# Second-layer queries interleaved with neighbouring stages, and the attention drain reordered around routing

**Trace summary.** One profiled execution on the slowest core, in us unless ns is written; L12 is line 12 of the kernel. 1 busy time (PEld: TensorE's weight loads), 2 busy tenths in 40 slices (PEclk: granted clock), 3 DMA queues, 4 the chain that ended last, 5 costly groups with the idle time before them and its releaser, 6 DMA issues.

```text
span 378.3 us, 6681 instructions
## 1 busy us (share of the span) xinstructions
PE 322.1 (85%) x2027; PEld 226.1 (60%) x2027; DVE 226.4 (60%) x697; ACT 178.6 (47%) x352; POOL 154.3 (41%) x218
## 2 busy tenths in 40 slices
PE   2985799899899986758999999998898899999910
PEld 2664546683344442337688788797776677777710
DVE  7459556559456757297488697886345634333524
ACT  2584536635355443424456656554154455555400
POOL 6479162400011216344001006427267777775670
PEclk9999689999999998956899999988559999999975
DMA  8789992000000000000000000101133233325034
GB/s 190 166 191 304 417 414 96 0 3 0 0 2 1 1 0 2 0 0 0 3 0 2 2 1 24 37 0 52 43 86 87 75 81 106 101 90 171 36 101 164
DMA packets 30797, 28.83 MB, mean 76 GB/s; under 512 B 8949, under 2 KB 27433, under 8 KB 30761
## 3 DMA queue, kind: packets, MB, share of 16 engines
q1 hardware_dynamic: 27643, 22.87, 20.9%
q0 software_dynamic: 2560, 5.28, 3.8%
q10 hardware_dynamic: 558, 0.25, 0.3%
HBM read 12.48 MB, written 15.91 MB: 75 GB/s over the span
## 4 chain that ended last, share of the span: by engine, by line
PE 53%; DVE 8%; issue 6%; ACT 4%; DMA 2%; POOL 1%; POOLq 0%; ACTq 0%; DVEq 0%; SPq 0%
PE bank L1176 7%; PE bank L1084 5%; PE bank L1179 5%; PE bank L1187 4%; PE bank L956 3%; PE bank L940 3%; PE bank L1064 3%; PE bank L1054 3%; PE bank L1191 2%; PE bank L1169 2%; DVE mx L1902 2%; PE bank L974 2%; PE bank L963 2%; PE bank L1049 2%; PE bank L763 1%
## 5 line engine op out<-in xcount | busy, mean ns | idle before, releaser
L706 POOL DMA_INDIRECT zd<-y_out,go_to x48 | 48.0, 1000 | 19.9 <-issue 14.1
L537 POOL TENSOR_SCALAR var_eps<-mom 128x4 f32<-128x4 f32 x16 | 3.7, 230 | 90.2 <-DVE mom L1577 90.1
L697 POOL DMA_INDIRECT xd<-xw,slot x32 | 32.1, 1003 | 14.4 <-issue 8.7
L1176 PE MATMUL bank<-xgT,f_now 128*128 128x128 f32 x192 | 33.3, 299 | 2.9 <-issue 2.9
L1398 ACT ACTIVATE hid<-bank,vcols 128x512 f32<-128x512 f32 x32 | 21.9, 689 | 27.3 <-PE bank L940 26.9
L1825 DVE TENSOR_TENSOR gh<-bank,hid 128x512 f32<-128x512 f32 x32 | 21.9, 688 | 20.5 <-ACT hid L1398 20.4
L1084 PE MATMUL bank<-v,room_a 128*128 128x18 f32 x256 | 33.7, 276 | 0.0
L1084 PEld LDWEIGHTS bank<-v,room_a 128*128 128x128 f32 x256 | 33.2, 210 | 0.0
L1902 DVE TENSOR_REDUCE mx<-bank 128x16 f32<-128x1232 f32 x16 | 23.0, 1437 | 16.7 <-PE bank L1054 16.7
L1176 PEld LDWEIGHTS bank<-xgT,f_now 128*128 128x128 f32 x192 | 26.8, 202 | 6.1 <-issue 3.9
L1459 ACT ACTIVATE room_c<-room_c 128x1232 f32<-128x1232 f32 x16 | 19.7, 1233 | 13.1 <-DVE room_c L1907 13.1
(11 more groups left out here) (259 smaller groups left out, 749.6 us busy)
## 6 DMA issues: line engine op xcount, KB each, us to landing
xd<-xw SPq DMA_DIRECT2D x2, 4680.0 KB, 22.4
xg<-xd SPq DMA_DIRECT2D x48, 65.0 KB, 1.9
zt<-zd SPq DMA_DIRECT2D x4, 512.0 KB, 4.3
f_w<-in_L_ffn_W SPq DMA_DIRECT2D x2, 768.0 KB, 7.5
x<-in_x SPq DMA_DIRECT2D x4, 256.0 KB, 5.6
out<-x SPq DMA_DIRECT2D x4, 256.0 KB, 2.3
we<-in_L_ffn_We SPq DMA_DIRECT2D x3, 256.0 KB
zd<-y_out,go_to POOLq DMA_INDIRECT x48, 2.5
```

The lines of the kernel that those rows point to most:

```text
L697: pool.indirect_dma_start(xd[r][:, :], bass.IndirectOffsetOnAxis(ap=slot[:, g, c:c + 1], axis=0), xw[:, g % 2, i, t, :], None, bounds_chec ...
L706: pool.indirect_dma_start(zd[:, :], bass.IndirectOffsetOnAxis(ap=go_to[:, p, i:i + 1], axis=0), y_out[:, p % RING, i, :], None, bounds_che ...
L1176: mm(to[:, P * i:P * (i + 1)], w[:, i, 0:P], xgT[:, p % 2, P * i:P * (i + 1)], start=True, stop=True, skip_group_check=True)
```

**Starting point.**

| what | value |
|---|---|
| time, median of 3 runs | 383.11 us (379.26 to 390.62) |
| profiled execution: its own time | 380.06 us |
| profiled execution: span | 378.3 us |
| TensorE (PE) busy | 322.1 us, 85% |
| VectorE (DVE) busy | 226.4 us, 60% |
| ScalarE (ACT) busy | 178.6 us, 47% |
| GpSimd (POOL) busy | 154.3 us, 41% |
| PE in the chain that ended last | 53% of the span |

**Computes.**

```python
x = x + _L0_xattn_ref(_layernorm(x), ctx_1024, mask, ...)      # one head
x = x + _L0_ffn_ref(_layernorm(x), ...)                        # encoder, 8 experts, top 2, decoder, layernorm
x = x + _L1_xattn_ref(_layernorm(x), ctx_1024, ctx_1024, ...)  # 16 heads of 8
x = x + _L1_ffn_ref(_layernorm(x), Wr, W1, W2, W3)             # 8 experts, top 2

# _L1_xattn_ref
query, key_, value = q @ Wq.T + bq, k @ Wk.T + bk, v @ Wv.T + bv
weights = softmax(qh @ kh.T / sqrt(8))
out = (weights @ vh) @ W0.T + b0
# _L1_ffn_ref
w, idx = top_k(xf @ Wr, 2); w = softmax(w)
h, g = xf @ W1[e], xf @ W3[e]
y = (silu(h) * g) @ W2[e]          # summed over the two experts with w
```

**Change tried.**

- The queries of group 0 are made inside the first-layer loop of group 3, in bank 7. Those of group 1 are made between the steps of group 3's spikes and decode, in bank 4. Those of groups 2 and 3 are made in rounds 3 and 6, in bank 6.
- Scores of sequence 0 are issued right after the last expert matmuls; round 1 follows the decode.
- On VectorE the second layernorm of groups 2 and 3 is spread over rounds 0 to 4; on GpSimd its steps are reordered.
- In the drain the weights and values of the last sequences come ahead of group 2's positions, and both hidden products of pair 0 are issued inside the drain. VectorE copies the first pair's weights ahead of the routing, and later copies weights two pairs ahead, after the gated product, where it copied them one ahead, before it.
- `RING` (output tiles) goes from 4 to 6, `XRING` (gathered row tiles) from 6 to 4.

The core of the diff:

```diff
-RING = 4
-XRING = 6
+RING = 6
+XRING = 4
...
@@ TensorE: first-layer loop
+            def queries1(g, bk):
+                pe.wait_ge(xnT_done, LN_C + g + 1)
+                mm(bank[bk][:], w1T[:, 0, :], xnT[:], start=True, stop=True).then_inc(q1_ps, 1)
...
+                    if g == G - 1 and e == 1:
+                        pe.wait_ge(dc_done, G - 2)
+                        ln_transpose(LN_C)
+                    if g == G - 1 and e == 4:
+                        queries1(0, 7)
                     if g and e == 6:
+                        if g == G - 1:
+                            pe.wait_ge(q1_done, 1)
                         decode(g - 1)
...
-            pe.wait_ge(gh_done, G * E)
-            q1(0, 3, 2)
-            experts0(G - 1, E - 2)
-            q1(1, 3, 2)
-            spikes(G - 1)
-            decode(G - 1)
-            q1(2, 3, 2)
...
+            pe.wait_ge(gh_done, G * E)
+            experts0(G - 1, E - 2)
+            pe.wait_ge(hide_done, 1)
+            pe.wait_ge(c_ones, 3)
+            pe.wait_ge(relu_done, G * E)
+            scores1(0)
+            pe.wait_ge(oS_done, G)
+            ln_transpose(LN_C + 1, 4)
+            spikes(G - 1)
+            queries1(1, 4)
+            decode(G - 1)
+            scores1(1)
+            pe.wait_ge(q1_done, 2)
+            pe.wait_ge(dc_done, G)
+            weights_T(0, 0)
+            last_weights_T(0, 0)
+            for b in range(2, 8):
+                attention1(b, {3: 2, 6: 3}.get(b))
...
@@ TensorE: drain
             L = B - 1
-            ln_transpose(LN_D + 2, 4)
-            heads_T(L - 2, (L - 2) % 4)
             weights_T(L, L % 4)
             pe.wait_ge(s1_shifted, 2 * B)
             last_weights_T(L, L % 4, 0)
+            heads_T(L - 2, (L - 2) % 4)
+            ln_transpose(LN_D + 2, 3)
+            values1(L - 1, (L - 1) % 4)
             project1(L - 2)
             logits1(2, 2, 0)
-            values1(L - 1, (L - 1) % 4)
+            values1(L, L % 4, 1)
+            rows_T(0)
+            heads_T(L - 1, (L - 1) % 4)
+            heads_T(L, L % 4, 3)
+            project1(L - 1)
+            pe.wait_ge(xgT_done, 1)
+            pe.wait_ge(w_done[0], 1)
+            pe.wait_ge(w_done[1], 1)
+            hidden_pair(0, W3_AT, bank[4], h3_ps)
+            project1(L, 3)
             pe.wait_ge(lg_done, G + 3)
             positions(2, 2, 0)
-            values1(L, L % 4, 1)
-            heads_T(L - 1, (L - 1) % 4)
-            project1(L - 1)
-            heads_T(L, L % 4, 3)
-            pe.wait_ge(pTb_done, B)
-            rows_T(0)
-            project1(L, 3)
-            pe.wait_ge(at1_done, B)
-            step(0)
+            rows_T(1)
+            hidden_pair(0, 0, bank[1], h1_ps)
...
@@ VectorE: second layernorm, rounds, drain, steps
-            ln_apply(LN_C, 0, 0)
+                    if g == G - 1 and e == 0:
+                        ln_apply(LN_C, 0, 0)
+            ln_apply(LN_C + 1, 1, 1)
             decoded_apply(G - 2)
-            decoded_gain(G - 2)
-            add2(G - 2)
-            ln_apply(LN_C + 1, 1, 1)
-            stats2_of(G - 2)
-            ln_apply(LN_C + 2, 2, 2)
-            decoded_moments(G - 1)
...
-            attention1(0, after_add=decoded_last)
-            attention1(1, after_add=lambda: ln_apply(LN_C + G - 1, G - 1, G - 1))
+            attention1(0, after_add=third_group)
+            attention1(1, after_add=third_rows)
+            attention1(2, after_add=lambda: add_decoded(G - 1))
+            attention1(3, after_add=lambda: stats2_of(G - 1, 1))
+            attention1(4, after_add=lambda: ln_apply(LN_C + G - 1, G - 1, G - 1))
...
-            def step(p, second=lambda: None):
-                if p + 1 < PAIRS:
-                    weights(p + 1)
-                second()
+            def step(p, extra=lambda: None):
                 gated(p)
                 targets(p)
+                if p + 2 < PAIRS:
+                    weights(p + 2)
+                extra()
...
             tables(0)
-            logits1_copy(2, 2, 0)
-            finish(L - 2)
-            choose1(2, 0)
-            choose1(2, 1)
-            normalize1(L - 1, (L - 1) % 4)
-            slots(2, 2, 0)
             dve.wait_ge(ld_f1, 16 * N_F1)
             weights(0)
+            normalize1(L - 1, (L - 1) % 4)
+            finish(L - 2)
+            logits1_copy(2, 2, 0)
+            choose1(2, 0)
             normalize1(L, L % 4, 1)
             finish(L - 1)
+            choose1(2, 1)
             finish(L, 3)
             ln_moments_of(LN_D + G - 1, 0, 0)
-            step(0)
-            ln_apply(LN_D + G - 1, G - 1, 0)
-            step(1, lambda: logits1_copy(G - 1, 5, 0))
-            choose1(G - 1, 0)
-            choose1(G - 1, 1)
-            step(2)
-            slots(G - 1, 6, 0)
-            step(3)
-            tables(1)
+            slots(2, 2, 0)
+            weights(1)
...
```

More of the change, by code:

```diff
@@ L657, in _ @@
                 add_bias(g - 1)
-                decoded_scale(g - 1)
                 if g >= 2:
                     ln_scale(LN_C + g - 2, g - 2)
+                decoded_scale(g - 1)
             pool.wait_ge(y_ps, G * E)
             for b in range(B - GH_SLOTS, B):
+                if b == B - GH_SLOTS + 4:
+                    ln_scale(LN_C + 2, 2)
+                    decoded_scale(G - 1)
+                    add_bias(G - 1)
                 key_block(b)
[L665 to L669, removed]
             pool.wait_ge(ld_bias, 16 * N_BIAS)
             for g in range(G):
+                if g == G - 1:
+                    ln_scale(LN_C + G - 1, G - 1)
                 pool.wait_ge(ln_applied, (LN_C + g + 1) * TPG)
@@ L1060, in weights_T @@
                 since(pe, pTa_done, b, 0)
-                if b in (7, 11, 15):
+                if b in (7, 11):
                     pe.wait_ge(xnT_done, LN_D + b // 4)
@@ L1118, in positions, with attention1 @@
                    incl[:].rearrange("p (e c) -> p e c", e=E)[:, :, KC - 1], start=True, stop=True).then_inc(pos_ps, 1)
-            def attention1(b, queries_mm=lambda: None, logits=None, routed=None):
+            def attention1(b, queries=None, logits=None, routed=None):
                 j = b % 4
                 scores1(b)
-                queries_mm()
+                if queries is not None:
+                    pe.wait_ge(at1_done, b - 2)
+                    ln_transpose(LN_C + queries, 6)
                 if logits is not None:
@@ L1133, in attention1 @@
                     weights_T(b - 1, j - 1)
+                if queries is not None:
+                    queries1(queries, 6)
                 if b >= 3:
                     project1(b - 3)
+                if queries is not None:
+                    pe.wait_ge(q1_done, queries + 1)
                 if logits is not None:
@@ L1204, in step @@
                 second()
-                if p == 0:
-                    pe.wait_ge(pTa_done, B)
                 if p < PAIRS:
@@ L1414, in sigmoid_dec, with query_rows_copy, queries_copy @@
                 fn(dc[:].rearrange("p t d -> p (t d)"), bank[7][:], ACT.Sigmoid).then_inc(dc_done, 1)
+            def query_rows_copy(g, bk):
+                ln_copy(LN_C + g, q1_ps if g else enc_ps, g or 2 * G, bk)
+            def queries_copy(g, bk):
+                act_e.wait_ge(q1_ps, g + 1)
+                fn(wideT[:, N * g:N * (g + 1)], bank[bk][:], ACT.Identity, bias=bqs[:, 1:2],
+                   scale=float(DH) ** -0.5).then_inc(q1_done, 1)
             for g in range(G):
@@ L1426, in _ @@
                         sigmoid_dec(g - 1)
[L1428 to L1434, removed]
+                    if g == G - 1 and e == 2:
+                        query_rows_copy(0, 7)
+                    if g == G - 1 and e == 5:
+                        queries_copy(0, 7)
             mixed(G - 1)
-            q1_copy(1, 3, 2)
+            query_rows_copy(1, 4)
             sigmoid_c2s(G - 1)
+            queries_copy(1, 4)
             sigmoid_dec(G - 1)
-            q1_copy(2, 3, 2)
             def weights_copy(b, j):
@@ L1472, in rows_apply, with attention1 @@
                        bias=shift[:, t:t + 1], scale=rstd[:, t:t + 1]).then_inc(ln_applied, 1)
-            def attention1(b, before=lambda: None, middle=lambda: None):
+            def attention1(b, before=lambda: None, middle=lambda: None, queries=None,
+                           after_exp=lambda: None):
                 j = b % 4
                 before()
+                if queries is not None:
+                    query_rows_copy(queries, 6)
                 if b >= 3:
@@ L1481, in attention1, with router_copy @@
                     weights_copy(b - 1, j - 1)
+                if queries is not None:
+                    queries_copy(queries, 6)
                 if b < B:
                     exp1(b, j)
+                after_exp()
                 if 1 <= b < B + 1:
                     last_weights_copy(b - 1, j - 1)
-            def router_copy(g):
```

(77 more changed lines are left out.)

**Predicted.** TensorE was taken to bound both changed stretches, though in the two transitions it waits on other engines at half clock. The terms 8 + 5 + 2 = 15 us off 383.1 gave 368 us, range 359 to 379.

**Effect.** The changed kernel takes 370.17 us (median; 382.88 us before), and the ratio of the times is 0.97 with a 95% interval of 0.9641 to 0.9759: 3% faster. The prediction was 368 us in a range of 359 to 379. The profiled execution took 369.07 us with a span of 367.3 us, 11.0 us less than before.

A forecast was written before the change was run, and what follows sets the result against it.

The forecast's parts named there:

- Transition: Between first-layer experts and round 4: scores 15 us earlier, less 8, plus half of 6, less 2; about 8 us gained.
- Spread of VectorE's work: First four rounds: spreading VectorE's layernorm work wins back half of the 6 us excess over settled rounds.
- Loop: First-layer loop of group 3: takes about 2 us of query work, subtracted from the gain.
- Chains in rounds 3 and 6: Rounds 3 and 6: two dependent query chains cost about 2 us each beyond what round 3 has now.
- Drain: Second transition: the 1.46 us routing wait goes and half of the half clock's 8 us cost; 5 us gained.
- Weights copied two pairs ahead: Expert pairs after the drain: gaps like the 1.22 us ahead of a pair go; about 2 us in three pairs.
- The way to the other side: Query copies stall group 3's loop and rounds 3, 6; drain's half clock stays; 381 or slightly above 383 us; slower 0.04.

The follow-up runs named there:

- VectorE's work left packed: Kernel with late scores, with VectorE's layernorm of group 3 put back into round 0 except the last apply; 376.25 us, ratio 0.9921.
- late scores: Changed kernel with sequence 0's scores back behind group 3's decode and VectorE's last group 2 layernorm steps ahead of round 0; 378.6 us, ratio 0.9878.

**Why the prediction was right.**

**The cause.** The kernel is 3% faster (370.17 us against 382.88 us) because the first transition, between the expert loop of the first layer and the attention rounds of the second, became shorter: from the last expert products in the loop to the scores of sequence 4 it took 48.44 us before and takes 34.82 us after. With the old drain put back the kernel still took 371.05 us (ratio 0.9774); with the new drain alone it took 381.04 us (ratio 1.0021). Within the transition the larger share is that three query chains no longer stand in the gap. Putting them back there made the way to the scores of sequence 14 8.5 us longer, and moving them with VectorE's work left packed made it 8.3 us shorter; 2.4 us of that was lost again in the loop. Spreading VectorE's layernorm of the last group over the rounds gave 3.2 to 3.4 us. These two shares are read from one profile of each kernel and hold the half clock that goes with the waits. Whole times do not settle them: with the queries back in the gap ten executions took 371.98 to 383.93 us, with them moved and late scores 372.84 to 382.72 us.

**Transition, forecast 8 us, measured 12.2 us at round 4 and 11.8 us at round 15.** The size was too low and one reason was wrong. The forecast counted 15 us for the first scores coming earlier and took off 8 us for what would then stand behind them. The first scores do come 15.3 us earlier (143.69 against 158.98), but for the rounds that is worth nothing. With the scores of sequence 0 put back behind the decode, round 4 came 33.56 us after the last loop products, and it comes 34.82 us after them in the changed kernel. (As a whole that kernel took longer, 372.84 and 378.37 us, with the loss behind the rounds; why stays open.) With early scores VectorE is the engine that TensorE waits for: the scores of sequences 2 and 3 wait 2.33 and 2.70 us for the subtraction, and VectorE is busy 5.00 of 5 us from 160 to 165 us. The right count takes the chains out of the gap. Each was a transpose, a copy by ScalarE, a product and another copy, with TensorE idle for 0.7 us at each first copy; the last also held up the first scores for 1.09 us. The first followed an idle of 2.50 us, which ended at 143.39 us, right after VectorE finished group 0's normalized rows (142.21 us and 1.08 us long); these now fall into the loop too.

That early scores give nothing is also not the whole story. In the changed kernel two of VectorE's layernorm applies between the early softmax rounds took 3.33 and 3.06 us; with late scores the same two took 1.11 and 2.06 us. These 3.2 us stand in the stretch that VectorE bounds. Whether early scores would pay without them was not tried.

**Half clock in the transition.** It was not in the forecast of that term. Before, the granted clock was at 1.2 GHz for about 24 us between 145 and 184 us, in three stretches which followed idle times of 2.50, 1.09 and 1.79 us of TensorE (one of 3.10 us lies inside the second). After it was so for about 10 us. Of the 13.6 us that the transition gained, at most 7 us can be this, half of the 14 us less at half clock (an estimate); how much of it is the clock and how much shorter waiting was not separated.

**Spread of VectorE's work, forecast 3 us, measured 3.2 to 3.4 us.** The forecast took half of the 6 us by which the first four rounds exceeded settled ones. The size was right, up to the scores of sequence 14; at round 4 the same comparison gives 3.3 us with the queries moved and 8.0 us with them in the gap.

**Loop, forecast 2 us of cost, measured 2.4 us** (52.81 us before and 55.19 us after, between the loop's first and last expert products). The chain holds 0.63 and 1.02 us of TensorE work, and TensorE also waits 0.63 us ahead of its transpose and 0.81 us at the next expert step, where it waited 0.33 us before. So it was not hidden in a loop whose engines wait for each other.

**Chains in rounds 3 and 6, forecast about 2 us each, and left out of the sum.** Group 3's chain makes round 6 7.3 us long, where it was 5.1 us before. Round 3 had a chain before and has one now; with late scores it took 7.3 us with its chain, and 5.3 us in the kernel that had only round 6's. So the price was right and the 2.2 us for the one that is new were not taken off.

**Drain, forecast 5 us gained, measured 2.6 us lost.** This step failed. The argument was that removing the wait for routing would also shorten the half clock around it. The wait of 1.46 us did go, but the half clock grew, from 23.9 to 30.7 us. The forecast saw only the last 17 us of it (265 to 282 us) and not the two stretches of 3.4 us ahead. In the changed kernel the clock fell between 239 and 240 us, before the reordered instructions of TensorE, and stayed at half but for some 3 us until 273.7 us. From the scores of sequence 15 to the first result products 35.70 us passed; with the old drain behind the same rounds it was 33.51 us. The 6.8 us more at half clock would account for up to 3.4 us (an estimate), enough for the loss. The mean clock shows that this was no accident of one profile: 0.893 to 0.905 in three executions of the changed kernel, 0.911 to 0.915 in four with the old drain, and on the old rounds 0.890 against 0.899 in the median. Why the new order goes with a lower clock stays open; as the fall came before TensorE reached anything that was moved, the order of its instructions cannot be the direct reason for that fall.

**Weights copied two pairs ahead, forecast 2 us, measured 2.1 us** from the first result products to the last matmul (77.95 us before, 75.82 after). The gaps of 0.60, 1.22 and 1.04 us ahead of the first pairs are gone. With the old drain and steps put back, gaps of 0.59, 1.22 and 1.04 us were there again. That it was the weight copies is argued: the order of the drain and both rings changed with them, and none was tested by itself.

**The way to the other side** that the prediction named was that query copies stall the loop and rounds 3 and 6, and that the drain's half clock stays. Half of it came: the loop and round 6 paid 2.4 and 2.2 us, and the drain's half clock not only stayed but grew. The gain in the transition covered both.

So the mechanism was right about where most of the gain would come from, and only in part about why. That the total was nearly right (15 us forecast, 12.7 us measured between the medians, 11.0 us between the profiled spans) is luck: a transition that gave 4 us more than forecast made up for about half of what the drain fell short of its forecast, 7.6 us.

**What to carry to other kernels.**

Where short dependent chains (transpose, copy, product, copy) stand one behind another in a gap between two loops, put each into a stretch in which the engines have other work; here that gave some 8.3 us for three chains with no work removed, less 2.4 us that one of them cost in its new place. Starting the consumer earlier gave nothing for the rounds here, where the next engine in the line was already full, so look first at which engine the round waits for. A gain that rests on the clock coming back sooner has to be measured; here the order that removed a wait ran at a lower mean clock.

**What the runs showed of the hardware.**

The granted clock fell where I did not expect it. These are windows of the changed kernel around its second fall:

```profile
234.00:237.00 3.00, 3.00 (x30) 2.54 (x29) 2.83 (x8) 1.70 (x5) 0.00 (x0) 1.00 0.00 0
237.00:240.00 3.00, 2.88 (x27) 2.11 (x26) 2.43 (x10) 1.58 (x3) 0.76 (x2) 0.93 0.00 0
240.00:243.00 3.00, 3.00 (x17) 2.55 (x13) 2.36 (x7) 0.37 (x1) 1.05 (x4) 0.50 0.00 0
```

TensorE had been busy 5.88 of 6 us when the clock went from 2.4 to 1.2 GHz. The Trainium skill, in "TensorE: Matmul & The Clock Gate", section "Part 1: The HAM clock gate", says that the throttled state is the default and that activity releases it. The first dip agrees, with idle times of 1.61 and 2.33 us in the changed kernel just ahead of the fall between 157 and 158 us. This second fall does not follow from that sentence, and there the measurement decides. It is not peculiar to the new order either: the kernel before fell to half clock for 3.4 us with TensorE busy all the time.

```profile
244.00:248.00 4.00, 4.00 (x23) 2.87 (x22) 3.53 (x10) 1.15 (x3) 0.00 (x0) 0.57 0.00 0
```

VectorE's layernorm applies took very different times for the same four instructions. In the kernel before:

```profile
164.32 1.11 DVE L1842 TENSOR_SCALAR dn<-dc,mom,rstd 128x128 f32<-128x128 f32 x4
```

In the changed kernel, on VectorE:

```profile
157.38 3.33 DVE L1621 TENSOR_SCALAR xn<-x,mom,rstd 128x128 f32<-128x128 f32 x4
160.64 3.06 DVE L1857 TENSOR_SCALAR dn<-dc,mom,rstd 128x128 f32<-128x128 f32 x4
```

and on GpSimd at that time:

```profile
157.39 2.02 POOL L616 TENSOR_TENSOR kblk<-k1T,sel 128x308 f32<-128x308 f32 x3
159.37 3.72 POOL L675 TENSOR_TENSOR x<-x,b_all 128x512 f32<-128x512 f32 x3
```

With GpSimd's products and additions beside them the applies took 3.1 to 3.3 us instead of 1.1 us, about 2 us more each, in a stretch that VectorE bounds. The kernel before has slow ones too: one at 170.99 us took 2.95 us, beside GpSimd additions from 169.62 to 173.35 us. The first of the two, in the kernel with late scores, where GpSimd was idle from 160.75 to 163.27 us:

```profile
162.08 1.11 DVE L1621 TENSOR_SCALAR xn<-x,mom,rstd 128x128 f32<-128x128 f32 x4
```

In the kernel with VectorE's work packed, the one at 156.68 us ran beside GpSimd until 158.55 us and took 2.21 us; the next, at 158.81 us with GpSimd idle, took 1.11 us. The Trainium skill has it in "SBUF — State Buffer", section "Who interferes with whom": VectorE's two-port operations, `tensor_scalar` among them, and GpSimd hold a shared port pair by turns, each for a whole instruction. The traces agree: the same apply took 3.33 us with GpSimd's work beside it and 1.11 us without. No run was made to test this, and the ports themselves are not seen in a trace.
